# The first set of pairs is loaded ahead of tile 4's rows and multiplied in tile 2; tiles 6 to 9 are written behind tile 3's first half

**Profiler page.** The page is one execution under the profiler, slowest core; times in us unless marked ns, Lnnn a source line. Parts: engine busy times, 40 slices in busy tenths (PEclk is TensorE's granted clock), DMA queues, the critical chain, the costliest instruction groups (busy, mean ns, idle before and its releaser), DMA issues.

```text
span 295.9 us, 3096 instructions; the slowest of 8 cores (288.4 to 295.9 us)
## 1 busy us (share of the span) xinstructions
PE 272.1 (92%) x958; PEld 177.0 (60%) x958; DVE 231.0 (78%) x166; ACT 206.8 (70%) x229; POOL 248.5 (84%) x88
## 2 busy tenths in 40 slices
PE   5999999901999999999989999999999999999995
PEld 2433464701476767676666757675848585858784
DVE  2278859517698969698888997749999999979731
ACT  2168785409496968686868879764989898988603
POOL 5772899329999999999999999996999999999500
PEclk9999999965699999999999999999999999999999
DMA  5699997999496957879499950899999895000000
GB/s 113 118 211 244 216 209 149 213 229 209 75 220 115 221 122 163 189 138 199 100 220 126 208 112 12 155 213 226 223 211 227 186 223 134 0 2 0 0 0 0
DMA packets 22385, 43.88 MB, mean 148 GB/s; under 512 B 13601, under 2 KB 14130, under 8 KB 18530
## 3 DMA queue, kind: packets, MB, share of 16 engines
q1 hardware_dynamic: 20162, 40.54, 65.2%
q10 hardware_dynamic: 1184, 2.10, 2.9%
q0 software_dynamic: 1024, 1.05, 2.1%
HBM read 40.27 MB, written 2.10 MB: 143 GB/s over the span
## 4 chain that ended last, share of the span: by engine, by line
PE 62%; POOL 18%; issue 13%; DMA 3%; SPq 2%; DVE 1%; ACT 1%; DVEq 0%; POOLq 0%
PE y L822 18%; PE y L778 14%; POOL zl L325 12%; PE y L828 11%; PE y L802 6%; POOL rows L316 5%; DMA xrot<-x_rows 3%; PE y L809 3%; PE y L849 3%; PE y L815 1%; PE y L842 1%; PE topA L842 1%; PE y L790 1%; PE other L838 1%; SPq L300 1%
## 5 line engine op out<-in xcount | busy, mean ns | idle before, releaser
L325 POOL TENSOR_TENSOR zl<-z,zh 128x2048 fp32r<-128x2048 f32 x46 | 210.2, 4596 | 3.3 <-ACT zh L521 3.2
L693 DVE TENSOR_TENSOR z<-topA,xrot 128x2048 f32<-128x2048 f32 x48 | 109.7, 2286 | 18.9 <-POOL zl L325 15.3
L521 ACT ACTIVATE zh<-z 128x2048 fp32r<-128x2048 f32 x48 | 91.8, 1913 | 42.3 <-DVE z L693 42.2
L822 PE MATMUL y<-zh,w1h 128*128 128x512 f32 x192 | 74.9, 390 | 0.3 <-ACT zh L521 0.2
L822 PE MATMUL y<-zh,w1l 128*128 128x512 f32 x192 | 74.8, 390 | 0.0
L828 PE MATMUL y<-zl,w1h 128*128 128x512 f32 x192 | 58.8, 429 | 15.4 <-POOL zl L325 15.4
L504 ACT ACTIVATE topA<-y,cols 32x512 f32<-32x512 f32 (+1 forms) x96 | 62.3, 649 | 3.2 <-PE y L781 0.8
L778 PE MATMUL y<-z,w 128*128 128x512 f32 x128 | 59.7, 610 | 1.2 <-DVE sum_low L704 0.6
L828 PEld LDWEIGHTS y<-zl,w1h 128*128 128x128 f32 x192 | 36.0, 191 | 31.5 <-POOL zl L325 18.0
L316 POOL DMA_INDIRECT rows<-in_table,table_rows x32 | 31.8, 994 | 13.2 <-issue 7.0
L778 PEld LDWEIGHTS y<-z,w 128*128 128x128 f32 x128 | 24.9, 196 | 28.6 <-issue 27.3
(11 more groups left out here) (70 smaller groups left out, 180.9 us busy)
## 6 DMA issues: line engine op xcount, KB each, us to landing
xrot<-x_rows SPq DMA_DIRECT2D x120, 256.0 KB, 8.0
xoth<-x_rows SPq DMA_DIRECT2D x56, 64.0 KB, 6.0
x_rows<-rows SPq DMA_DIRECT2D x32, 64.0 KB, 2.9
zps<-zqh SPq DMA_DIRECT2D x12, 64.0 KB, 2.0
z<-in_w ACTq DMA_DIRECT2D x1, 640.0 KB, 5.5
rows<-in_table,table_rows POOLq DMA_INDIRECT x32, 7.8
z<-in_w ACTq DMA_DIRECT2D x1, 512.0 KB
xlow<-x_rows SPq DMA_DIRECT2D x8, 64.0 KB, 7.9
```

Source lines behind the costliest of these rows:

```text
L325: nc.gpsimd.tensor_tensor(zl[:, i, :, :], z[:, i, :, :], zh[:, i, :, :].bitcast(F32), ALU.subtract).then_inc(z_low[i], 1)
L521: nc.scalar.activation(zh[:, i, :, :], z[:, i, :, :], ACT.Copy).then_inc(z_high[i], 1)
L693: nc.vector.tensor_tensor(z[:, i, :, :], hidden, x, ALU.mult).then_inc(z_made[i], 1)
L822: mm = nc.tensor.matmul(y1[:, t % 2, :], w[:, i, j, :], zh[:, i, j, :], start=False, stop=False)
```

**Old kernel.**

| | before |
|---|---|
| time, median of 3 | 297.77 us (295.79 to 297.94) |
| profiled execution: time | 297.75 us |
| its span, slowest core (core 7) | 295.9 us |
| spans of the 8 cores | 288.4 to 295.9 us |
| PE / DVE / ACT / POOL busy, share of the span | 92% / 78% / 70% / 84% |
| core 7, 42 to 58 us: PE busy, granted clock, DMA share | 16.00 us, 1.00, 0.89 |
| core 7, 58 to 74 us: PE busy, granted clock, DMA share | 2.15 us, 0.61, 1.01 |
| core 7, 74 to 90 us: PE busy, granted clock, DMA share | 16.00 us, 0.85, 0.74 |
| core 7, 90 to 110 us: PE busy, POOL busy, granted clock | 20.00 us, 19.55 us, 1.00 |

**Reference program.**

```python
e = stack([tbl_f[ids[:, f]] for f in range(32)], axis=1)     # 1024 x 32 fields x 64
hidden = e
for i in range(2):                                            # two layers of 128 outputs
    z = einsum('bhd,bfd->bhfd', hidden, e)                    # every product of a hidden row and a field
    y = relu(einsum('bcd,oc->bod', z.reshape(B, -1, 64), w[i]) + b[i])
    hidden, direct = (y[:, :64], y[:, 64:]) if i == 0 else (None, y)
    finals.append(direct)
h = concatenate(finals, axis=1).sum(-1)                       # 1024 x 192
h = relu(concatenate([h, dense_ctx], 1) @ W_top1 + b_top1)
y = relu(h @ W_top2 + b_top2) @ W_top3
```

**Modification.**

`SET_AT` moves the first set from tile 1 to tile 2. In SP's loop a set's six loads now stand between `load_other(u)` and the first half of `load_x(u)`, instead of behind both halves; with this the first set is loaded in the iteration t = 1 (ahead of tile 4's `xrot`) and the second in t = 7 (ahead of tile 10's). The writes of tiles 6 to 9 move out of the part ahead of the loop into iteration t = 0, between the halves of tile 3's `xrot`. The constants also place `products_set`, `round_set` and `low_set` on POOL and ACT, by `if t in SET_AT`.

```diff
-SET_AT = (1, 8)
+SET_AT = (2, 8)
...
-EARLY_WRITES = 10
+EARLY_WRITES = 6
+SET_WRITES = 10
...
             for t in range(TILES):
-                if EARLY_WRITES <= t + WRITE_AHEAD < TILES:
+                if SET_WRITES <= t + WRITE_AHEAD < TILES:
...
                     load_other(sp, u)
+                    if t + 1 in SET_AT:
+                        k = SET_AT.index(t + 1)
+
+                        for m in SETS[k]:
+                            for v in range(PAIR_TILES * m, PAIR_TILES * (m + 1)):
+                                sp.wait_ge(x_written[v], 32)
+                        if k:
+                            sp.wait_ge(set_made, k)
+                        else:
+                            sp.wait_ge(alone_late_made, 1)
+                        load_set(k)
                     sp.wait_ge(plain_made, t + 1)
                     sp.wait_ge(mixed_made, t + 1)
                     sp.wait_ge(z_made[1], t + 1)
                     load_x(sp, u, [0])
+                    if t == 0:
+                        for w in range(EARLY_WRITES, SET_WRITES):
+                            sp.wait_ge(gathered[w], 16 * GATHERS)
+                            for copy in range(2):
+                                write_x(sp, w, copy)
                     sp.wait_ge(z_made[0], t + 1)
                     sp.wait_ge(z_made[2], t + 1)
                     load_x(sp, u, [1])
-                if t + 1 in SET_AT:
-                    k = SET_AT.index(t + 1)
-
-                    for m in SETS[k]:
-                        for u in range(PAIR_TILES * m, PAIR_TILES * (m + 1)):
-                            sp.wait_ge(x_written[u], 32)
-                    if k:
-                        sp.wait_ge(set_made, k)
-                    else:
-                        sp.wait_ge(alone_late_made, 1)
-                    load_set(k)
```

**Estimate beforehand.** The prediction took POOL to bind, with a transfer behind it: 10.1 us gained less 1.5 us given back, about 8.5 us net off core 7's span, giving 289.5 us, range 285.5 to 295.5.

**Outcome.** New time over old: 0.9731, so faster.

The kernel after takes 289.3 us, the median of three executions (288.28, 289.29 and 289.73 us), beside 297.32 us before (the median of four). The ratio is 0.9731, with a 95% interval of 0.9673 to 0.9789: about 8.0 us faster.

A forecast was written before the change was run, and what follows sets the result against it.

The forecast's parts named there:

- The wait as the main term, 10.1 us: POOL in tile 1 waits 10.1 us for the first set's last rows; moving the product to tile 2 gains that.
- The 1.5 us given back for tile 5's rows behind the copies into zps: In the first set, tile 5's rows stand behind copies that wait for zql; POOL was to lose 1.5 us.
- DVE would lose its 3.5 us for tile 3's rows: Tile 3's rows, now ahead of eight writes, were to spare DVE most of a 3.5 us wait.
- The set would have about the same bytes ahead of it and be wanted near 71 us: First set, landing at 64.7 us before, was to be wanted near 71 us, so POOL would not wait.
- The way to the other side: Moved writes delay the set and tile 4's rows 8 to 10 us; DVE and POOL wait later; about 299 us.
- The slow clock: PE's granted clock, 0.61 during its tile 1 wait, would recover; nothing added, since PE then waits for POOL.

**Why the prediction came out right in its size, and what in it was wrong.**

**The cause.** The kernel is faster because POOL no longer stands for the first set's rows. Before, the set's product (zq) stood in tile 1 of POOL's program, and POOL waited there 2.5 to 10.1 us, depending on the core, for rows that had not landed; its next zl (the low part that PE needs for the second layer), PE and ACT stood with it. In tile 2 it comes to the product at 72.2 us, after the rows. On core 4 the stretch that held the wait (on POOL, from the product ahead of it, za, to the second set's product) went from 131.31 to 121.71 us, by 9.60 us, where the wait was 9.57. With the product alone moved and every transfer where it was, the kernel took 288.91 us (ratio 0.9715), as fast as the whole change (0.9731).

**The wait as the main term, 10.1 us: right as a mechanism, too large as a term of the time.** It was read on core 7, the worst core, and 8.0 us came of it. That core also reached the stretch first (za at 44.20 us; core 4 at 45.17, core 0 at 45.91), and the time follows the slowest core, another one after the change. From core 7 before (295.9 us) to core 4 after (286.6 us), the span fell by 9.3 us: 9.95 from the middle stretch, 0.96 from the rest, less 1.61 for a later start. Over the executions the time fell by 8.0 us: every core before, less its own wait, would end at 284.5 to 285.9 us, but the slowest core of the three executions after ended at 286.5 to 287.9 us. Why one core or another lies over the rest by that much was not tried.

**The 1.5 us given back for tile 5's rows behind the copies into zps: wrong.** The wait came, as forecast, but on DVE (4.34 us on core 4), and POOL, which sets the pace there, did not feel it. The step inferred a cost on POOL from the 2.6 us that it stood in the second set, where the copies stand ahead of the rows too. There, before the change, DVE stood 5.57 us for rows and POOL 2.55 us behind it (core 7); in the first set a wait of DVE of up to 5.6 us did not reach POOL (core 4, with the product alone moved). In the first set POOL still has gathers between its products; that this makes the room is likely, but was not tried. With the wait taken away by issuing the copies behind the rows, the time was the same within the intervals: ratio 0.9718. This term was 1.5 us too pessimistic and the first 2.1 us too hopeful, so they largely cancelled: that 289.5 us lay so near is luck.

**DVE would lose its 3.5 us for tile 3's rows: right, and worth nothing of itself.** The kernel with only the product moved kept 2.5 us of that wait on core 4, stood another 5.6 us for tile 5's rows, and was as fast.

**The set would have about the same bytes ahead of it and be wanted near 71 us: right in the second half.** It was wanted at 72.2 us. But it had fewer bytes ahead of it: on core 4 its transfers into `xhigh` took 4.1 us to land in the median, 8.3 us before, so that it landed by about 64 us though it was issued 1.5 us later (an estimate from the issue and these times; 65.2 us before). The moved writes let the first of tile 3's rows out ahead of them; before, the DMA engines were only 0.62 busy on core 4 from 46 to 52 us, as these rows came late. The prediction gave the writes no gain of their own; moved alone they are worth one (293.98 us, ratio 0.9868), since they shorten the same wait to 5.6 us at most. The gains do not add: once the product stands in tile 2, there is no wait left to shorten.

The Trainium skill's page "DMA: Bandwidth & Descriptors" (section "Two DMAs through the same engine are not ordered") asks that the issuing engine wait on the first transfer's semaphore before it issues a dependent one. SP does so here for the gathers ahead of every write, and everything behind such a wait on SP would stand as well. The trace shows little of that price: on core 0 before, SP stood 1.4 us once for a gather, and on core 7 not at all between 28 and 50 us. What held tile 3's rows back until 47.79 us on core 7 was that single issues took up to 5.84 us.

**The way to the other side,** in which SP stands for the moved writes and the set and tile 4's rows come 8 to 10 us late, did not come. On core 4 SP issued the set from 55.14 us on (53.99 before) and tile 4's `xrot` from 59.36 us on (60.08 before).

**The slow clock was counted as nothing, and that held.** PE's granted clock between 58 and 74 us rose from 0.66 to 0.89 on core 4. But in the stretch behind it POOL was busy nearly without a gap (15.83 of 16 us between 74 and 90 us), and the middle stretch fell by the wait alone.

**What to carry to other kernels.**

Where an engine works in program order and is the one that sets the pace, look at what stands in its program behind a step that waits for a transfer; moving the step later by one round needs no faster transfer, and cost nothing here, where its result had room. Before adding up the gains of several moves, ask whether they shorten the same wait. And read a wait on all cores: the worst one can show more than the time will give back (10.1 us here, for 8.0), and a wait of an engine with room, here 8.1 us of DVE, may be worth nothing. Before a stand of the issuing engine is put down to the semaphore in the program, look at its single issues: here they were long themselves.

**What the runs showed of the hardware.**

- The same program met the same transfer at quite different times on the eight cores: the wait for the set's rows was 2.5 us on core 0 and 10.1 us on core 7. Most of that lies in the issue. SP's timeline on core 0:

```profile
32.13 10.89 SPq L295 DMA_DIRECT2D x_rows<-rows  x12
...
48.89 0.59 SPq L392 DMA_DIRECT2D xlow<-x_rows  x1
```

On core 7 the twelve writes took 14.92 us, and the set's first issue came at 53.76 us, 4.9 us later than on core 0. Its transfers into `xhigh` took 7.9 us to land there in the median, and 7.1 us on core 0. The other 1.7 us is that core 7 was earlier at za. Reaching the rows later made the cores alike: from za to the second zq, cores 4 and 0 took 131.31 and 124.17 us before, and 121.71 and 121.72 us after. What makes the issues of one core longer than those of another was not tried.
- An issue on SP can itself be long: on core 7 before, one write of 64 KB kept SP for 5.84 us and another for 3.96 us, where the median of the twelve was 0.47 us. The DMA engines were 1.00 to 1.03 busy then.
- TensorE's clock followed its standing. On core 4 before, it was granted 0.50 of 2.4 GHz, that is 1.2 GHz, from 64 to 70 us, while PE stood; it was 0.91 from 74 to 90 us and 1.00 from 90 to 110 us, with PE busy throughout. In the kernel after, with a stand of 2.6 us just before, it was 0.72 from 64 to 70 us. The Trainium skill's page "TensorE: Matmul & The Clock Gate" (section "What's actually happening") has the lower clock as the resting state, which activity lifts; the trace agrees.
